# Edge features of the last layer made one edge stage earlier and kept in DRAM

## The diff under test

The raw features, now with the edge's weight as row 64 and ones below it, are loaded in the third stage. There TensorE makes two products of them (one with the first layer's weights, one with a padded matrix whose row 64 is Wt and row 65 bt), ScalarE takes a Relu of the one and a sigmoid of the other, TensorE makes the second product, VectorE weighs it, and SyncE stores the group's features to DRAM. The last stage loads them. All that made them there is gone.

```diff
@@ -354,15 +354,15 @@
             (c.bn2_all[:, :], A["L3_gnn_bn2"][0:D].partition_broadcast(P)),
             (c.cols[:, 0:1], A["L3_gnn_be1"]),
             (c.cols[:, 1:2], A["L3_gnn_be2"]),
-            (c.cols[:, 2:3], A["L3_gnn_Wt"]),
-            (c.cols[:, 3:4], A["L3_gnn_bt"]),
+            (c.wt[ER:ER + 1, :], A["L3_gnn_Wt"]),
+            (c.wt[ER + 1:ER + 2, :], A["L3_gnn_bt"]),
             (c.inv_deg[:, :], A["degree_cols"][:, :]),
             (c.scale2[:, :], A["scale2_cols"][:, :]),
         ]
         with nc.Block() as block:
             @block.sync
             def _(sp):
-                sp.wait_ge(padded, 2)
+                sp.wait_ge(padded, 3)
                 for dst, src in loads:
                     sp.dma_start(dst, src).then_inc(loaded, 16)
                 sp.wait_ge(loaded, 16 * len(loads))
...
@@ -1176,29 +1177,32 @@
         out = sb("out", [P, 2, QUAD, D])
         p_acc = [ps(f"p_acc{j}", [P, SPAN]) for j in range(2)]
         p_out = [ps(f"p_out{j}", [P, QUAD, D]) for j in range(2)]
+        ef = sb("ef", [P, 2, QUAD, P])
+        if layer == 2:
+            raw = sb("raw", [P, 2, SPAN])
+            h1 = sb("h1", [P, 2, SPAN])
+            tw = sb("tw", [P, 2, SPAN])
+            p_e1 = ps("p_e1", [P, SPAN])
+            p_e2 = ps("p_e2", [P, SPAN])
+            p_tw = ps("p_tw", [P, SPAN])
         if layer == 3:
             xT = sb("xT", [P, 2, QUAD, P])
             msg = sb("msg", [P, 2, QUAD, D])
-            raw = sb("raw", [P, 2, SPAN])
-            weight = sb("weight", [P, 2, SPAN])
-            h1 = sb("h1", [P, 2, SPAN])
-            tw = sb("tw", [P, 2, SPAN])
-            ef = sb("ef", [P, 2, QUAD, P])
             p_T = ps("p_T", [P, QUAD, P])
             p_z = ps("p_z", [P, QUAD, D])
-            p_e1 = ps("p_e1", [P, SPAN])
-            p_e2 = ps("p_e2", [P, SPAN])
         (indexed, consumed, hot, scaled, summed, emptied, fixed, carried, finished, ready, passed, passed_act,
-         turned, copied, product, message, e_h1, e_relu, e_tw, e_done, e_ef, cleared_carry, padded) = sems(
+         turned, copied, product, message, e_h1, e_relu, e_tw, e_done, e_ef, cleared_carry, padded, passed_sp) = sems(
             nc, ctx, L, "indexed", "consumed", "hot", "scaled", "summed", "emptied", "fixed", "carried", "finished",
             "ready", "passed", "passed_act", "turned", "copied", "product", "message", "e_h1", "e_relu", "e_tw",
-            "e_done", "e_ef", "cleared_carry", "padded")
+            "e_done", "e_ef", "cleared_carry", "padded", "passed_sp")
         got = c.got
         stored = Ring(nc, f"{L}_stored", 2)
         drained = nc.alloc_semaphore(f"{L}_drained")
+        if layer == 2:
+            raw_in = Ring(nc, f"{L}_raw_in", 2)
+            ef_out = Ring(nc, f"{L}_ef_out", 2)
         if layer == 3:
-            raw_in = Ring(nc, f"{L}_raw_in", 2)
-            weight_in = Ring(nc, f"{L}_weight_in", 2)
+            ef_in = Ring(nc, f"{L}_ef_in", 2)
 
         with nc.Block() as block:
             @block.gpsimd
...
@@ -1218,15 +1222,30 @@
 
             @block.sync
             def _(sp):
-                def load_features(g):
+                def load_raw(g):
                     if not g.real:
                         return
                     cols = bass.ds(g.n * SPAN, SPAN)
                     wait(sp, e_h1, g.n - 1)
+                    sp.sem_inc(passed_sp, 1)
                     sp.dma_start(raw[0:ER, g.b, :], A["raw64"][:, cols]).then_inc(raw_in[g.b], 16)
-                    wait(sp, e_tw, g.n - 1)
-                    sp.dma_start(weight[:, g.b, :], A["weight"][cols].partition_broadcast(P))\
-                        .then_inc(weight_in[g.b], 16)
+                    sp.dma_start(raw[ER:ER + 1, g.b, :], A["weight"][cols]).then_inc(raw_in[g.b], 16)
+
+                def store_features(g):
+                    if not g.real:
+                        return
+                    sp.wait_ge(e_ef, g.n + 1)
+                    sp.sem_inc(passed_sp, 1)
+                    sp.dma_start(features_at[:, bass.ds(g.n * SPAN, SPAN)],
+                                 ef[:, g.b, :, :].rearrange("c k p -> c (k p)")).then_inc(ef_out[g.b], 16)
+
+                def load_features(g):
+                    if not g.real:
+                        return
+                    wait(sp, product, g.n - 1)
+                    sp.sem_inc(passed_sp, 1)
+                    sp.dma_start(ef[:, g.b, :, :].rearrange("c k p -> c (k p)"),
+                                 features_at[:, bass.ds(g.n * SPAN, SPAN)]).then_inc(ef_in[g.b], 16)
 
                 def store(g):
                     if not g.real:
...
@@ -1239,20 +1258,26 @@
                     sp.dma_start(sums[bass.ds(row, SPAN), :].rearrange("(p k) d -> p k d", k=QUAD),
                                  out[:, g.b, :, :]).then_inc(stored[g.b], 16)
 
-                if layer == 3:
+                if layer == 2:
                     sp.wait_ge(c.raw64_ready, 16)
                     sp.wait_ge(padded, 1)
 
                 def step(g):
-                    if layer == 3:
+                    if layer == 2:
+                        load_raw(g)
+                        store_features(g.back(2))
+                        store(g.back(3))
+                    else:
                         load_features(g)
-                    store(g.back(5 if layer == 3 else 3))
+                        store(g.back(5))
                 walk_groups(sp, step, 5 if layer == 3 else 3)
                 row = sp.value_load(c.group_row[0:1, GROUPS:GROUPS + 1], min_val=0, max_val=R + SPAN)
                 sp.dma_start(sums[bass.ds(row, P), :], c.zeros[:, 0:D]).then_inc(drained, 16)
                 sp.wait_ge(drained, 16)
                 for b in (0, 1):
                     sp.wait_ge(stored[b], 16 * (GROUPS // 2))
+                    if layer == 2:
+                        sp.wait_ge(ef_out[b], 16 * (GROUPS // 2))
 
             @block.scalar
             def _(act):
...
@@ -1270,10 +1295,8 @@
 
                     wait(act, e_done, g.n - 1)
                     act.activation(h1[:, g.b, :], p_e1[:, :], ACT.Relu, bias=c.cols[:, 0:1]).then_inc(e_relu, 1)
-                    act.wait_ge(weight_in[g.b], 16 * g.round + 16)
                     wait(act, e_ef, g.n - 1)
-                    act.activation(tw[:, g.b, :], weight[:, g.b, :], ACT.Sigmoid, scale=c.cols[:, 2:3],
-                                   bias=c.cols[:, 3:4]).then_inc(e_tw, 1)
+                    act.activation(tw[:, g.b, :], p_tw[:, :], ACT.Sigmoid).then_inc(e_tw, 1)
 
                 def relu_message(g):
                     if not g.real:
...
@@ -1302,13 +1325,13 @@
                 if layer == 3:
                     def step(g):
                         copy_indices(g)
-                        features(g)
                         empty(g.back(3))
                         relu_message(g.back(2))
                     walk_groups(act, step, 3)
                 else:
                     def step(g):
                         copy_indices(g)
+                        features(g)
                         empty(g.back(1))
                         take_out(g.back(2))
                     walk_groups(act, step, 2)
...
@@ -1328,9 +1351,11 @@
                 def features(g):
                     if not g.real:
                         return
-                    pe.wait_ge(raw_in[g.b], 16 * g.round + 16)
+                    pe.wait_ge(raw_in[g.b], 32 * g.round + 32)
                     wait(pe, e_relu, g.n)
-                    pe.matmul(p_e1[:, :], c.we1[:, :], raw[:, g.b, :], start=True, stop=True).then_inc(e_h1, 1)
+                    wait(pe, e_tw, g.n)
+                    pe.matmul(p_e1[:, :], c.we1[:, :], raw[:, g.b, :], start=True, stop=True)
+                    pe.matmul(p_tw[:, :], c.wt[:, :], raw[:, g.b, :], start=True, stop=True).then_inc(e_h1, 1)
 
                 def features2(g):
                     if not g.real:
...
@@ -1344,7 +1369,7 @@
                         return
                     wait(pe, message, g.n)
                     pe.wait_ge(copied, g.n + 1)
-                    pe.wait_ge(e_ef, g.n + 1)
+                    pe.wait_ge(ef_in[g.b], 16 * g.round + 16)
                     for k in range(QUAD):
                         pe.matmul(p_z[:, k, :], xT[:, g.b, k, :], c.wn1a[:, :], start=k == 0, stop=False)
                         pe.matmul(p_z[:, k, :], ef[:, g.b, k, :], c.wn1b[:, :], start=False, stop=False)
...
@@ -1391,23 +1416,23 @@
 
                 if layer == 3:
                     def step(g):
-                        features(g)
                         finish(g.back(4))
                         turn(g.back(1))
-                        features2(g.back(1))
                         add_up(g.back(3))
                         multiply(g.back(2))
                     walk_groups(pe, step, 4)
                 else:
                     def step(g):
+                        features(g)
                         add_up(g)
```

(18 more changed lines are left out.)

## What the kernel has to compute

```python
# third layer
h = segment_sum((x * cj)[src], dst) * ci
...
# fourth layer
ef = relu(edge_attr @ We1 + be1) @ We2 + be2      # 64 -> 128 -> 128
tw = sigmoid(ts @ Wt + bt)                        # one number an edge -> 128
ef = ef * tw
msg = relu(concatenate([x[src], ef], axis=1) @ Wn1 + bn1) @ Wn2 + bn2
out = segment_sum(msg, dst) + x
```

## The kernel as it stood

| | before |
|---|---|
| time, median of 3 | 4247.22 us |
| profiled execution | 4257.85 us, span 4256.3 us |
| TensorE, VectorE, ScalarE, GpSimd busy | 82%, 73%, 50%, 45% |
| third stage, 2400 to 2700 us | TensorE 208.39 of 300 us at 0.67 of its full clock, GpSimd 218.56, ScalarE 72.04, DMA 0.33 |
| node stage behind it, 3000 to 3100 us | TensorE 60.12 of 100 us at 0.50, VectorE 93.15 |
| last stage, 3400 to 3700 us | TensorE 297.25 of 300 us at 1.00, GpSimd 173.83, ScalarE 123.68, DMA 0.48 |

### Its profile

How to read it: one execution, slowest core, us unless ns; L and a number is a source line. 1 busy time by engine, 2 the same in 40 slices (tenths; PEclk the granted TensorE clock), 3 DMA queues, 4 the chain that set the end, 5 groups by cost and what they waited for, 6 DMA issues and landing times. The chain is left out here.

```text
span 4256.3 us, 112427 instructions
## 1 busy us (share of the span) xinstructions
PE 3472.5 (82%) x18787; PEld 2540.1 (60%) x18959; DVE 3089.2 (73%) x13490; ACT 2141.7 (50%) x6374; POOL 1931.4 (45%) x2461
## 2 busy tenths in 40 slices
PE   1399997777699999999888667775666999998887
PEld 1388887666655555555555455554555777776444
DVE  6798997777789999999888323227995444445777
ACT  0133334555667777777666322224554444443666
POOL 0277774222144444444333577773333555554332
PEclk9999999999999999999999766665556999999999
DMA  5155555555422222222499433336774444444776
GB/s 181 38 112 109 111 110 141 164 165 165 148 57 57 57 57 57 57 57 57 121 287 285 125 102 102 100 99 199 231 230 151 139 141 143 139 141 144 227 229 204
DMA packets 492585, 578.83 MB, mean 136 GB/s; under 512 B 83616, under 2 KB 340774, under 8 KB 492184
## 3 DMA queue, kind: packets, MB, share of 16 engines
q0 software_dynamic: 94080, 233.17, 21.3%
q1 hardware_dynamic: 341982, 242.10, 19.3%
q10 hardware_dynamic: 56448, 102.79, 6.5%
HBM read 370.46 MB, written 222.91 MB: 139 GB/s over the span
## 5 line engine op out<-in xcount | busy, mean ns | idle before, releaser
L1214 POOL DMA_INDIRECT group_gathered<-rows,group_idx x784 | 741.5, 946 | 448.6 <-ACT group_idx L1264 215.1
L996 PE MATMUL edge_p_z<-w,edge_xT 128*128 128x512 f32 x1568 | 748.8, 598 | 0.0
L1094 DVE SCALAR_TENSOR_TENSOR edge_pick<-edge_p_z,is_rel,edge_pick 128x128 f32<-128x128 f32 x2352 | 645.6, 342 | 25.8 <-issue 14.7
L811 POOL DMA_INDIRECT edge_gathered<-rows,edge_idx x392 | 372.4, 950 | 492.2 <-PE edge_p_T L974 473.8
L1671 PE MATMUL node_p_y<-node_sumrows,node_place 128*128 128x128 f32 x2352 | 431.4, 337 | 198.1 <-DVE node_place L1711 140.1
L1671 PEld LDWEIGHTS node_p_y<-node_sumrows,node_place 128*128 128x128 f32 x2352 | 379.9, 238 | 356.0 <-issue 226.7
L1019 PEld LDWEIGHTS edge_p_sum<-edge_msg,edge_one_hot 128*128 128x128 f32 x3136 | 444.2, 191 | 190.6 <-issue 98.6
L811 POOL DMA_INDIRECT edge_gathered<-in_x_aug,edge_idx x392 | 371.8, 949 | 299.9 <-ACT edge_idx L795 194.4
L1019 PE MATMUL edge_p_sum<-edge_msg,edge_one_hot 128*128 128x132 f32 (+1 forms) x3136 | 481.2, 276 | 2.5 <-DVE edge_acc L1121 2.5
L1292 ACT COPY group_totals<-group_p_acc 128x512 f32<-128x512 f32 x196 | 114.9, 586 | 605.8 <-PE group_p_acc L1375 408.7
L1601 ACT ACTIVATE node_out<-node_y,node_shift,node_rstd 128x128 f32<-128x128 f32 x784 | 321.6, 480 | 121.4 <-DVE node_shift L1779 120.8
(11 more groups left out here) (235 smaller groups left out, 7537.1 us busy)
## 6 DMA issues: line engine op xcount, KB each, us to landing
rows<-node_out ACTq DMA_DIRECT2D x294, 256.0 KB, 2.3
node_x<-rows POOLq DMA_DIRECT2D x294, 256.0 KB, 3.6
tight<-group_out SPq DMA_DIRECT2D x196, 256.0 KB, 2.2
node_sumrows<-tight SPq DMA_DIRECT2D x588, 64.0 KB, 2.7
sums<-edge_out SPq DMA_DIRECT2D x392, 66.0 KB
node_x<-in_x_aug POOLq DMA_DIRECT2D x98, 264.0 KB, 3.9
sums<-edge_out SPq DMA_DIRECT2D x392, 64.0 KB
group_weight<-by_dst_weight SPq DMA_DIRECT2D x98, 256.0 KB, 3.6
```

What stands on the lines that cost most here:

```text
L811: pool.indirect_dma_start(gathered[:, t.slot, :], None, rows_in, bass.IndirectOffsetOnAxis(ap=idx[:, t.slot:t.slot + 1], axis=0))\
L996: ins = pe.matmul(p_z[t.b][:, rels, :], x, c.w1[:, rels, :], start=True, stop=True)
L1094: dve.scalar_tensor_tensor(pick[:, r % 2, j, :], p_z[j][:, r, :], c.is_rel[:, bass.ds(t.n, 1), r], pick[:, r % 2, j, :], ALU.mult, ALU.add ...
L1214: pool.indirect_dma_start(gathered[:, g.b, k, :], None, rows_in, bass.IndirectOffsetOnAxis(ap=idx[:, g.b, k:k + 1], axis=0))\
```

## Measured

Change in run time: +6.3%.

The changed kernel takes 4518.53 us (4506.82 to 4526.58), the kernel before beside it 4249.69 us: a ratio of 1.063, interval 1.0599 to 1.0662. It is 269 us slower. The profiled execution took 4506.82 us, its span is 4505.3.

A forecast was written before the change was run, and what follows sets the result against it. The prediction took a loop over two groups, through ScalarE's index copies and the gathers, to bound both stages: third stage +176 us, last stage -50, clock some +10, net about +135, giving 4382 us, range 4300 to 4470.

The forecast's parts named there:

- terms of 14.3 us: Third stage, two groups: products 0.4 and 3.1, transposes 0.6, Relu and sigmoid 1.4, emptying to indices 1.4, gathers 0.9 and 4.7, landing 1.8.
- a cost of 176 us: Third stage: the loop through ScalarE's list lifts a group from 5.2 to 7.0 us, 1.8 us x 98.
- 10 for TensorE's clock: Third stage: some 10 us allowed for added products costing more if TensorE's clock stays at 0.6 to 0.7.
- the step that failed: Last stage: removing the second wide product, about 1.03 us, shortens the two-group loop, 6.5 to 6.0 us a group, gaining 50 us.
- The 12.0 us forecast: Last stage: the loop over two groups falls from 13.0 to about 12 us, so 6.0 us a group.
- The cost forecast: Whole kernel: third stage cost 176 us, some 10 us for the clock, last stage gain 50 us; net about +135 us.
- The rival: Gathers run ahead: third stage near 5.4 us a group, last 5.1, ending near 4130 us; chances 0.12 faster, 0.03 within 0.2%.

## Afterwards

### Why the prediction was right in direction and wrong in size

**The cause.** The change slowed the kernel because work was put into, and left in, a loop that no engine's busy share shows: gathered rows land, TensorE and ScalarE work through their lists, ScalarE copies the indices of the group after the next, GpSimd gathers. With the indices copied one group earlier in the third stage alone, the kernel fell from 4518.53 to 4311.64 us, from 1.063 to 1.012 of the kernel before. Copied earlier in the last stage as well, and with SyncE's output store ahead of its feature load there, it took 4123.81 us; the last stage took 488 us, and 735 with the same store order and the old index order there. The kernel is then 3.0% faster than before the change, with all the added products, the store and the load still in it.

**The third stage: the loop was right, its clock was priced too low.** The prediction added up terms of 14.3 us, took 14 for two groups, 7.0 a group, and made of it a cost of 176 us, plus 10 for TensorE's clock. The stage got 206 us longer. At a granted clock of 1.00 a round took 13.4 us, less than was added up. But over 600 us the clock was 0.90: the same product took 1.92 us in one group and 1.02 in the next, rounds with slow products took up to 16.2 us, and the stage's 709 us are 14.5 a round. By these numbers an estimated 50 us of the stage are the clock's, where 10 were allowed. With earlier indices the clock was 1.00, at 5.4 us a group.

**The last stage: the step that failed.** The prediction took the 1.03 us of the second feature product out of the loop, from 13.0 to 12 us for two groups, and counted 50 us won. The stage lost 38 us, at 13.6 us a round (667 us over 49). Three terms were wrong.
- The product was not on the path. While it ran, TensorE's list loaded the column offsets of the sums into registers, which takes 0.77 us, and the sums start behind that load. From the last transposition's start to the first step of the sums were 1.07 us with the product between them and 1.02 without it. So about 0.05 us came back, not 1.03. The 13.0 us, too, were no clean measure of the loop: TensorE was busy for 495.03 of 500 us there and waited for gathered rows for 2.3 us only, so they were nearly the pace of its own work.
- The clock was left out here. In the 36 rounds from 3577 to 4071 us, 26 take 13.0 to 13.4 us, no less than before. The other ten, all with slow products, take 14.2 to 16.0, and the mean of all is 13.7. That is an estimated 0.6 us a round, 28 us over the stage.
- The load's traffic was put at nothing. The prediction weighed the store in the third stage and not the load in the last. The load of 256 KB waits for the same products as the index copy and, with the output's store, moves while the gathers do. Where TensorE waits for a group's last row, the row was turned 2.2 us (median) after the gather's end, against 1.80 in the round that the prediction read. With 32 KB for 256 KB this was 1.6 us, and the stage took 614 us for 667, at a clock of 0.99 for 0.95.

The 12.0 us forecast, about 1.0 for the product, 0.2 by which rounds without slow products exceed the 13.0, and 0.6 for the clock add up to 13.8, close to the 13.6 of the stage. The sum is an estimate; no run put the product back alone, and none held the clock. The Trainium skill, "DMA: Bandwidth & Descriptors", section "Issuing engines are not separate DMA queues", says that transfers of all issuing engines run on the same 16 DMA engines and interleave; the landing times of 2.2 us with the large load and 1.6 with the small one agree.

The cost forecast was 135 us net and came to 269. Of the 134 us between them 88 lie in the last stage and 20 in the third; most of the rest is that the profiled executions lie 249 us apart and the medians 269. The direction was right for the reason given, the third stage's loop.

**What looked like the cause and was not.** VectorE waited 266.0 of 500 us for the output's store, behind a wait that it did not need. With the store sent first the wait went, and the kernel took 4567.15 us: the store was slack. TensorE's mean clock in the last stage fell from 0.95 to 0.83; in a round of it TensorE ran no more than two transpositions in 4.0 us before the slow products, which lie inside the loop. That the idle time brought the clock down is argued from the order of these rows; no run separates the two. The Trainium skill, "TensorE: Matmul & The Clock Gate", section "Loop structure matters more than you think", warns that TensorE goes cold where it waits long for a transfer between products; this run agrees, with the same eight products at 1.91 us behind waits of 1.65 and 0.99 us and at 1.05 us without them. Whether the store's wait would bind with early indices in both stages and the old order on SyncE was not run.

**The rival.** "Gathers run far enough ahead that the loop does not close" was the way to 4130 us. It did not hold as the change stood; with the gathers made to run ahead the kernel took 4123.81 us, so its price was right. Earlier indices alone do not explain that: in the kernel before, moved in the last stage only, they gave 4233.78 us, since TensorE is full there at 6.4 us a group. Taking the products away pays only once the loop is open: 488 us for 611 in the last stage, against 14 to 17 us more in the third.

The Trainium skill, "Perfetto Trace Analysis", section "Identifying the Most-Contended Engine", says to optimize the engine with the highest occupancy first, and warns that TensorE's busy time is a poor measure of its headroom. Here TensorE, busy for 297.25 of 300 us, was relieved and the stage grew longer. The next section, "Optimization Strategy", says to find the gaps and the semaphore that ends them. Here, in the last stage, these are 31.9 us for gathered rows, and GpSimd's waits before a group's first gather; both lie in the loop.

### What to carry to other kernels

Before moving work from a full engine to an idle stage, write down for both stages the loop that returns to each buffer: landing, every list entry that stands ahead of the next request, the request, landing again, divided by the number of buffers. A request for data (an index copy, a load) belongs ahead of work that waits for a later result in the same list; this order alone was worth 189 us in the third stage (709 to 520). A wait that an engine shows is a cost only if it lies in that loop. An instruction that is taken out of the loop saves its time only if nothing else of the same list ran beside it: here 1.03 us of product hid 0.77 us of register load.

### What the runs showed that was not expected

- A stage that is held by a loop can also lose TensorE's clock, and the slow products lengthen the loop: in the last stage 0.83 at 7.7 us a group, 0.95 at 6.8, 1.00 at 5.0, with the same products in the list. How much of each period is the clock's and how much brought the clock down, no run separates.
- The gathers' releaser in the trace can be an engine whose semaphore had long come: in the last stage after the change the first gather of a group started at 3753.91 us, 0.83 us after the index copy that it waited for had ended, and was put down to transposes that it did not need.
- A group of four gathers starts every 5.0 us at GpSimd's own pace (0.95 us each and 0.30 between), which is the floor that both stages reach, nearly in the third (5.4) and fully in the last.
